# A four-layer graph network on one core: biases on VectorE, edge loads every sixteen steps, waits by fours, early rows

## The chip, the cores and the metric

One core of one Trainium2 chip runs the whole program in one launch. The metric is device time in microseconds (us), the median of the runs shown. An instruction's engine is named as in the profile: PE (TensorE), DVE (VectorE), ACT (ScalarE), POOL (GpSimd), and SP (SyncE, which here only issues transfers, waits and passes semaphores on).

## The reference, cut to what matters

There are 6250 nodes with 256 values each, and 106250 edges (src, dst), sorted by dst. Four layers follow each other, each inside `x = layernorm(x + layer(x))`:

```python
agg = segment_sum(x[src], dst)                       # layer 0 (gin), then two batchnormed products
q = x @ Wq.T + bq ; k = x @ Wk.T + bk ; v = x @ Wv.T + bv      # layer 1, 8 heads
p = exp(sim(q[dst], k[src]) - max) ; agg = segment_sum(p / s[dst] * v[src], dst)
sum3d = segment_sum(edge_attr @ W_sum + b_sum, src)  # layer 2: attributes, summed by src
a_in = mean of (x @ W_in.T)[src] by dst ; a_out = mean of (x @ W_out.T)[dst] by src   # layer 3, then a GRU cell
```

What matters below is: the gather and sum by dst of layer 0; q, k, v with their biases; the weighted sum of v in layer 1; and the edge rows sorted by src, which layer 2 sums.

## The kernel before, in words

Nodes are padded to 49 windows of 128, edges to 832 chunks of 128. A sum by dst is a product of a one-hot matrix (DVE, L200, four of them at a time) with 128 rows on PE. A chunk that crosses a border of windows takes two products, so a pass over the edges has 880 steps, a fixed number; which window a step belongs to is read from a table at run time. Four steps are a quad, eight chunks an oct, and rings hold sixteen steps (`U`).

The stages run one after the other, each ended by a barrier of all engines:

- `step_tables` makes the tables of steps. POOL waits for DVE's chunk numbers (L343) and then gathers 14 blocks of dst and src numbers (L287). SP loads the last column of dst, all of x, the numbers src_p and, fourth, src_cols (L251).
- `first_gather` gathers x[src], one chunk for each indirect transfer on POOL (L583, 832 of them), into a ring of sixteen. SP waits for each row of the ring, passes it on to PE as `s_here` (L142), and eight chunks later passes on that PE has used a chunk (`relay_used`). PE first clears eight banks of PSUM (L175) and then adds the steps up (L617). Beside it `bin_positions` finds the place of every edge in the order by src, first by counting and in the second half by ranks (L440, L442).
- `gin_mlp` and `gin_close_and_project` finish layer 0 and compute q, k and v. In the latter each window takes, on PE, a transpose (L1098), q with its bias (L1108, L1110), and k and v with theirs (L1112, L1114), each bias as a three-row bf16 product. ACT copies q (L1142) and k, v (L1148) out of PSUM. POOL scatters edge rows by src beside it (L1296).
- `edge_scores` and `softmax_weights` make the weights.
- `weighted_sums` loads the v rows of the edges a quad at a time (`v_edge`, SP, L1506), multiplies them by the weights on DVE (L1569) and adds them up on PE (L1549). Beside it POOL scatters the last 55 octs of edge rows to `bin_rows` (L1529). For these SP loads an oct into one of six slots (`load_late`, L1498); it waits until the oct that lay there is scattered. SP is one queue, so what it issues later waits with it. Where the loads of octs lie among the v loads is set by `WS_PACE`.
- `attr_sums` sums the edge attributes by src (L1779); its first loads need all the scatters. `attend_close` ends layers 1 and 2. `last_gathers` gathers for layer 3, first by dst as in `first_gather` (L2218, 832 chunks), then by src over 880 steps. `gru_close` ends the program.

The order of SP's queue around the change is set by these lines:

```python
for s in range(0, STEPS, QUAD):
    if s >= U:
        sp.wait_ge(s_weight, s + QUAD - U)
    sp.dma_start(ring[:, u:u + QUAD, :], k.v_edge[...])
    for n in range(s // WS_PACE, (s + QUAD) // WS_PACE):
        if WS_SLOTS + n < late:
            load_late(WS_SLOTS + n)
```

Of the kernel before, what the change touches and what calls it, by code (L numbers as in the profile page):

```python
# [6 lines left out]
BF16 = mybir.dt.bfloat16  # L7
# [15 lines left out]
U = 16  # L23
# [34 lines left out]
WS_PACE = 12  # L58
# [80 lines left out]
def relay_chunk(nc, sp, lasts, row, c, s_row, row0, s_here, s_sum, s_used):  # L139

    sp.wait_ge(s_row[c % U], row0 + 16 * (c // U + 1))
    sp.sem_inc(s_here, 1)  # L142
    if c >= BEHIND:
        lasts = relay_used(nc, sp, lasts, row, c - BEHIND, s_sum, s_used)
    return lasts


def relay_used(nc, sp, lasts, row, c, s_sum, s_used):

    if c % U == 0:  # L150
# [52 lines left out]
def step_tables(nc, k, dst_rows, src_rows, x_rows):  # L203
# [4 lines left out]
    with ExitStack() as ctx:  # L208
# [28 lines left out]
         s_turn, s_tab, s_dve, s_place, s_lasts) = sems(  # L237
            nc, k, "t_last", "t_x", "t_const", "t_ident", "t_lastf", "t_lastb", "t_count", "t_ended", "t_wps",
            "t_chunk", "t_gat", "t_rel", "t_rows", "t_turn", "t_tab", "t_dve", "t_place", "t_lasts")
# [3 lines left out]
        @block.sync  # L243
        def _(sp):

            sp.dma_start(last_i[:, :], dst_rows[:, P - 1:P].rearrange("c o -> o c"),
                         allow_slow_non_contiguous=True).then_inc(s_last, 16)
            sp.dma_start(k.X, x_rows.rearrange("(w p) d -> p w d", p=P)).then_inc(s_x, 16)

            sp.dma_start(k.src_p, k.src_rows).then_inc(s_x, 16)  # L250
            sp.dma_start(k.by_chunk, k.src_cols).then_inc(s_x, 16)  # L251
            sp.wait_ge(s_lasts, 4)
            sp.dma_start(k.last_row, k.lasts).then_inc(s_x, 16)
            sp.wait_ge(s_rel, 3 * RT)
# [4 lines left out]
            sp.wait_ge(s_x, 64)  # L259

        @block.gpsimd
        def _(pool):
# [20 lines left out]
                               pattern=[[1, P]], channel_multiplier=-1).then_inc(s_const, 1)  # L283
            pool.wait_ge(s_chunk, 1)
# [273 lines left out]
def first_gather(nc, k, table):  # L558

    width = D + 1  # L560
    with ExitStack() as ctx:
        room = Arena(k.side)
        room.take([P, NC], I32)
        ring = room.take([P, U, D + 1])
# [39 lines left out]
        def _(pe):  # L604
# [3 lines left out]
            for s in range(STEPS):  # L608
# [369 lines left out]
def gin_close_and_project(nc, k, a):  # L978

    with ExitStack() as ctx:  # L980
# [3 lines left out]
        three = room.take([3, 3 * D], BF16)  # L984
        ones = room.take([3, P], BF16)
        scratch = Arena(room.region[0:1, room.at:])
        rest = scratch.take([1, 4 * D])[:, 0:3 * D]
        bias = scratch.take([1, 3 * D])
        parts = scratch.take([1, 3, 3 * D], BF16)
# [9 lines left out]
        s_w, s_part, s_res, s_mom, s_root, s_inv, s_new, s_kept, s_zps, s_zt, s_qkv, s_kv, s_b, s_split, s_three = sems(  # L999
            nc, k, *(f"qkv_{n}" for n in ("w", "part", "res", "mom", "root", "inv", "new", "kept", "zps", "zt", "qkv",  # L1000
                                          "kv", "b", "split", "three")))
# [4 lines left out]
        def _(sp):  # L1006
            for n, name in enumerate(("L1_gnn_bq", "L1_gnn_bk", "L1_gnn_bv")):
                sp.dma_start(bias[:, n * D:(n + 1) * D], a[name]).then_inc(s_b, 16)
            sp.dma_start(wq[:, :, :], a["wq_t"].rearrange("(c p) m -> p c m", p=P)).then_inc(s_w, 16)
            sp.dma_start(wkv[:, :, 0:D], a["wk_t"].rearrange("(c p) m -> p c m", p=P)).then_inc(s_w, 16)  # L1010
            sp.dma_start(wkv[:, :, D:], a["wv_t"].rearrange("(c p) m -> p c m", p=P)).then_inc(s_w, 16)
            sp.wait_ge(s_split, 6)
# [17 lines left out]
        def _(dve):  # L1030
            dve.sem_inc(s_new, 2)
            dve.tensor_copy(ones, k.ones[0:3, :]).then_inc(s_split, 1)
            dve.wait_ge(s_b, 48)
# [44 lines left out]
            over_windows(dve, (scale, 2), (residual, 1), (widen, 0), (measure, 1), (shift, 0))  # L1078
# [7 lines left out]
        def _(pe):  # L1086
# [14 lines left out]
            def project(w, slot, nodes):  # L1101
# [6 lines left out]
                pe.matmul(qps[slot][:, 0:D], ones, three[:, 0:D], start=True, stop=False)  # L1108
# [3 lines left out]
                pe.matmul(kps[slot][:, :], ones, three[:, D:], start=True, stop=False)  # L1112
                for c in range(2):
                    ins = pe.matmul(kps[slot][:, :], turned[:, slot, c * P:(c + 1) * P], wkv[:, c, :], start=False,  # L1114
# [6 lines left out]
        def _(act):  # L1121
# [17 lines left out]
            def keep_q(w, slot, nodes):  # L1139

                act.wait_ge(s_qkv, w + 3)
                act.copy(k.side[:, node_window(w)], qps[slot][:, 0:D])  # L1142
# [7 lines left out]
            over_windows(act, (keep, 3), (keep_q, 5), (keep_kv, 5), (root, 1))  # L1150
# [317 lines left out]
def weighted_sums(nc, k):  # L1468

    with ExitStack() as ctx:  # L1470
# [66 lines left out]
        def _(pe):  # L1537
            pe.wait_ge(s_zeros, 1)
            clear_banks(pe, k, sums, zeros, s_sum, s_free)
            for s in range(STEPS):  # L1540
# [7 lines left out]
                pe.wait_ge(s_free, node[s % U] & NODE_BITS)  # L1548
# [172 lines left out]
def attr_sums(nc, k, a):  # L1721
# [3 lines left out]
    with ExitStack() as ctx:  # L1725
# [38 lines left out]
        def _(pe):  # L1764
# [4 lines left out]
            for s in range(STEPS):  # L1769
# [8 lines left out]
                pe.wait_ge(s_free, node[s % U] & NODE_BITS)  # L1778
# [407 lines left out]
def last_gathers(nc, k, a):  # L2186

    with ExitStack() as ctx:
# [33 lines left out]
        def _(sp):  # L2222
# [8 lines left out]
            for c in range(NC - BEHIND, NC):  # L2231
# [11 lines left out]
        def _(pe):  # L2243
# [4 lines left out]
            for t in range(2 * STEPS):  # L2248
# [6 lines left out]
                else:  # L2255
                    chunk_ready(pe, t, node[u], s_here)
# [3 lines left out]
                pe.wait_ge(s_free, (node[u] & NODE_BITS) + turn * NW)  # L2260
# [205 lines left out]
def build(nc, k, a):  # L2466
    with ExitStack() as ctx:
# [27 lines left out]
        k.by_chunk = Arena(k.side).take([P, NC], I32)  # L2495
# [101 lines left out]
```

## Time and profile before

| what | us |
| --- | --- |
| median of 3 runs (lowest, highest) | 6538.02 (6535.26, 6544.29) |
| the profiled execution, its own time | 6541.47 |
| its span in the trace | 6539.5 |
| mean granted clock of PE | 0.787 |
| PE, DVE, POOL busy | 5252.5 (80%), 3133.7 (48%), 4681.5 (72%) |

The stages, by the trace, from the span's start:

| stage | from | to |
| --- | --- | --- |
| step_tables | 0 | 57 |
| first_gather | 58 | 1153 |
| gin_mlp and what follows it | 1159 | 1502 |
| gin_close_and_project | 1502 | 1703 |
| edge_scores, softmax_weights | 1703 | 2925 |
| weighted_sums | 2927 | 3672 |
| attr_sums, attend_close | 3673 | 4137 |
| last_gathers (first half, second half) | 4139 (to 5190) | 6338 (from 5190) |
| gru_close | 6339 | 6530 |

Busy shares over the span mix stages with different limits, so the views below are each read inside one stage. In a group of instructions the number after "idle before" is the time for which the engine did nothing just ahead of them, and the names behind it are what ended that. "issue" means that nothing the profile shows was waited for.

### The profile page before, as it was taken

The page shows a single profiled execution, that of the slowest core. Times are in us where ns is not written, and L with a number is a line of the kernel's source. Part 1 is how long each engine was busy: PE and PEld are TensorE (multiplying, and loading weights), DVE is VectorE, ACT ScalarE, POOL GpSimd, SP SyncE. Part 2 cuts the span into 40 slices and gives each one's busy share as a digit, 9 for nine tenths or more (in the row PEclk, how much of TensorE's full clock was granted, in tenths as well). Part 3 has the DMA queues.
Part 4 walks back from the last instruction along what each step waited for, and adds up shares of the span by engine and source line. Part 5 has one row for each costly group of instructions (what it writes and reads, how often), then busy time and mean ns, then how long its engine had stood idle before and what let it go on. Part 6 is the DMA issues. An engine that isn't in the chain of part 4 may idle for free. (4 is left out here: it accounts for less than half of the span.)

```text
span 6539.5 us, 81592 instructions
## 1 busy us (share of the span) xinstructions
PE 5252.5 (80%) x17807; PEld 2983.2 (46%) x17807; DVE 3133.7 (48%) x6915; ACT 605.9 (9%) x1641; POOL 4681.5 (72%) x4729
## 2 busy tenths in 40 slices
PE   5778888677877877736667887899999989998887
PEld 3444444553433433324445676444444444444443
DVE  2223555574577777784556888311111133333327
ACT  0000000363100000010000003200000000000014
POOL 5777777676777777777776255777777777777765
PEclk8777888888876667758888999765655699999969
DMA  5444444544799999947777786433333344444456
GB/s 149 154 153 150 152 153 151 178 122 134 243 316 315 316 316 314 316 126 230 230 227 249 220 231 178 129 105 105 104 105 105 110 135 134 134 135 134 133 115 193
DMA packets 692973, 1176.79 MB, mean 180 GB/s; under 512 B 104194, under 2 KB 477553, under 8 KB 692426
## 3 DMA queue, kind: packets, MB, share of 16 engines
q0 software_dynamic: 224288, 633.55, 32.4%
q1 hardware_dynamic: 468156, 537.80, 25.8%
q8 instruction: 217, 3.56, 0.2%
q14 instruction: 202, 1.65, 0.1%
q10 hardware_dynamic: 110, 0.23, 0.0%
HBM read 876.99 MB, written 294.19 MB: 179 GB/s over the span
## 5 line engine op out<-in xcount | busy, mean ns | idle before, releaser
L2261 PE MATMUL l_sums<-big 128*128 (+1 forms) x3520 | 1597.2, 545 | 174.0 <-DMA big<-x_rows,place_tab 108.4
L200 DVE TENSOR_TENSOR big<-iota_row,dst_tab 128x512 f32<-128x512 f32 x660 | 457.2, 693 | 1640.9 <-PE l_sums L2261 853.5
L2218 POOL DMA_INDIRECT big<-x_rows,place_tab x880 | 865.1, 983 | 268.1 <-issue 242.2
L1182 POOL DMA_INDIRECT big<-kv_rows,idx_tab x880 | 832.0, 945 | 274.8 <-issue 228.2
L583 POOL DMA_INDIRECT big<-in_x,big x832 | 833.6, 1002 | 269.6 <-issue 244.6
L2218 POOL DMA_INDIRECT big<-x_rows,idx_tab x832 | 796.9, 958 | 261.1 <-issue 249.8
L1236 PE MATMUL es_q<-big 128*128 x1760 | 770.3, 572 | 180.8 <-DVE big L1255 177.1
L617 PE MATMUL l_sums<-big 128*128 x1760 | 711.5, 529 | 206.5 <-SPq L142 161.0
L2261 PEld LDWEIGHTS l_sums<-big 128*128 128x128 f32 x3520 | 722.1, 245 | 330.9 <-issue 300.0
L1549 PE MATMUL ws_sums<-big 128*128 128x264 f32 x1760 | 512.1, 452 | 223.7 <-DVE big L1569 219.5
L1236 PEld LDWEIGHTS es_q<-big 128*128 128x128 f32 x1760 | 397.2, 264 | 503.9 <-issue 477.4
L1296 POOL DMA_INDIRECT bin_rows<-staging,place_tab x392 | 460.6, 1175 | 203.9 <-issue 115.2
L617 PEld LDWEIGHTS l_sums<-big 128*128 128x128 f32 x1760 | 372.5, 245 | 505.8 <-issue 474.8
L1549 PEld LDWEIGHTS ws_sums<-big 128*128 128x128 f32 x1760 | 380.3, 224 | 356.5 <-issue 283.5
L1255 DVE TENSOR_TENSOR big<-es_q,big 128x256 f32<-128x256 f32 x880 | 371.1, 423 | 315.7 <-DMA big<-kv_rows,idx_tab 242.6
L183 PEld LDWEIGHTS l_spare<-ones 128*1 128x1 bf16 x1760 | 139.2, 79 | 838.0 <-issue 838.0
L1529 POOL DMA_INDIRECT bin_rows<-big,place_tab x288 | 330.4, 1147 | 87.8 <-issue 87.8
L1569 DVE TENSOR_TENSOR big<-big,sims 128x1024 f32<-128x1024 f32 x220 | 268.4, 1220 | 187.2 <-DMA big<-v_edge 186.3
L1260 DVE TENSOR_REDUCE sims<-big 128x8 f32<-128x256 f32 x880 | 355.4, 409 | 0.0
L200 DVE TENSOR_TENSOR big<-iota_row,bin_tab 128x512 f32<-128x512 f32 x220 | 152.4, 693 | 403.8 <-PE l_sums L2261 403.6
L183 PE MATMUL l_spare<-ones 128*1 128x1 bf16 x1760 | 288.8, 164 | 0.0
L1779 PE MATMUL as_sums<-sims 128*128 128x129 f32 x1760 | 246.2, 289 | 38.7 <-issue 19.1
(310 smaller groups left out, 5607.2 us busy)
## 6 DMA issues: line engine op xcount, KB each, us to landing
v_edge<-big SPq DMA_DIRECT2D x880, 128.0 KB, 4.3
big<-v_edge SPq DMA_DIRECT2D x220, 512.0 KB, 5.8
bin_rows<-big SPq DMA_DIRECT2D x110, 520.0 KB
sims<-bin_rows SPq DMA_DIRECT2D x110, 520.0 KB, 4.3
staging<-in_edges SPq DMA_DIRECT2D x68, 520.0 KB, 4.1
gate_rows<-big SPq DMA_DIRECT2D x49, 512.0 KB, 3.2
big<-gate_rows SPq DMA_DIRECT2D x49, 512.0 KB, 3.4
big<-in_edges SPq DMA_DIRECT2D x36, 520.0 KB, 4.4
```

The costliest lines, as they stand in the source:

```text
L183: pe.matmul(spare, ones[:, 0:1], ones[:, 0:1], start=True, stop=True)
L200: return dve.tensor_tensor(out, rows, columns.unsqueeze(2).to_broadcast([P, QUAD, P]), ALU.is_equal)
L583: pool.indirect_dma_start(ring[:, u, 0:D], None, table, bass.IndirectOffsetOnAxis(ap=k.by_chunk[:, c:c + 1], axis=0)).then_inc(s_row[u], 16)
L617: pe.matmul(sums[:, bank_of(node[u], width)], onehot[:, u % HALF, :], flat[:, bass.ds(slot_of(s, node[u], D + 1), width)], start=False, st ...
L1182: pool.indirect_dma_start(ring[:, u, :], None, k.kv_rows, bass.IndirectOffsetOnAxis(ap=k.idx[:, s:s + 1], axis=0)).then_inc(s_row[u], 16)
L1236: pe.matmul(qps[u % 4][:, 0:D], onehot[:, u % HALF, :], query[:, bass.ds(block_at[u] * D, D)], start=True, stop=True).then_inc(s_q, 1)
L1255: dve.tensor_tensor(prod[:, u % 2, :], qps[u % 4][:, 0:D], ring[:, u, 0:D], ALU.mult).then_inc(s_prod, 1)
L1260: dve.tensor_reduce(k.sims[:, at:at + HEADS], prod[:, u % 2, :].rearrange("p (h d) -> p h d", h=HEADS), AX.X, ALU.add).then_inc(s_sim, 1)
L1296: pool.indirect_dma_start(k.bin_rows, bass.IndirectOffsetOnAxis(ap=k.place[:, c:c + 1], axis=0), k.staging[:, g % 2, j, :], None).then_inc ...
L1549: pe.matmul(sums[:, bank_of(node[s % U], AW)], onehot[:, s % HALF, :], weighted[:, s % HALF, :], start=False, stop=True, skip_group_check= ...
L2218: pool.indirect_dma_start(ring[:, u, :], None, k.x3_rows, bass.IndirectOffsetOnAxis(ap=column, axis=0)).then_inc(s_row[u], 16)
L2261: pe.matmul(sums[:, bank_of(node[u] + turn, D)], onehot[:, u % HALF, :], flat[:, bass.ds(at, D)], start=False, stop=True, skip_group_check ...
```

## The change

It has four parts. First, `step_tables` loads src_cols second on SP, ahead of x, and POOL gathers the first sixteen chunks' rows there, ahead of its 14 gathers of numbers; `first_gather` then starts at chunk 16. Second, PE waits for rows (`s_here`) and for freed banks (`s_free`) once a quad, for the quad's last step, in place of every step, and SP passes on used chunks by fours; in the second half of `last_gathers` only the wait for banks is changed. Third, the biases of k and v are loaded to all partitions and added by DVE, which writes the sum where ACT's copy wrote; PE drops the bias product of k and v, and the bias that is split into three bf16 parts has 256 columns in place of 768. Fourth, `WS_PACE` is 16 in place of 12.

```diff
-WS_PACE = 12
+WS_PACE = U
...
-    if c >= BEHIND:
+    if c >= BEHIND and (c - BEHIND) % QUAD == QUAD - 1:
         lasts = relay_used(nc, sp, lasts, row, c - BEHIND, s_sum, s_used)
...
-    sp.sem_inc(s_used, 1)
+    sp.sem_inc(s_used, QUAD)
...
+            sp.dma_start(k.by_chunk, k.src_cols).then_inc(s_cols, 16)
             sp.dma_start(k.X, x_rows.rearrange("(w p) d -> p w d", p=P)).then_inc(s_x, 16)
             sp.dma_start(k.src_p, k.src_rows).then_inc(s_x, 16)
-            sp.dma_start(k.by_chunk, k.src_cols).then_inc(s_x, 16)
...
+            pool.wait_ge(s_cols, 16)
+            for c in range(U):
+                pool.indirect_dma_start(k.first_ring[:, c, 0:D], None, x_rows, bass.IndirectOffsetOnAxis(
+                    ap=k.by_chunk[:, c:c + 1], axis=0)).then_inc(k.s_row[c], 16)
             pool.wait_ge(s_chunk, 1)
...
-            for c in range(NC):
+            for c in range(U, NC):
                 u = c % U
-                if u % QUAD == 0 and c >= U:
+                if u % QUAD == 0:
                     pool.wait_ge(s_used, c + QUAD - U)
...
-                chunk_ready(pe, s, node[u], s_here)
                 if s % QUAD == 0:
+                    chunk_ready(pe, s + QUAD - 1, node[u + QUAD - 1], s_here)
                     pe.wait_ge(s_hot, s + QUAD)
-                pe.wait_ge(s_free, node[u] & NODE_BITS)
+                    pe.wait_ge(s_free, node[u + QUAD - 1] & NODE_BITS)
...
+            def add_bias(w, slot, nodes):
+                if w == 0:
+                    dve.wait_ge(s_bias, 32)
+                dve.wait_ge(s_qkv, w + 3)
+                if w >= KV_SETS:
+                    dve.wait_ge(s_out[w % KV_SETS], 16 * (w // KV_SETS))
+                dve.tensor_tensor(kv[:, w % KV_SETS, :], kps[slot][:, :], bias_kv, ALU.add).then_inc(s_kv, 1)
-            over_windows(dve, (scale, 2), (residual, 1), (widen, 0), (measure, 1), (shift, 0))
+            over_windows(dve, (scale, 2), (residual, 1), (widen, 0), (measure, 1), (shift, 0), (add_bias, 5))
...
-                pe.matmul(kps[slot][:, :], ones, three[:, D:], start=True, stop=False)
...
-            def keep_kv(w, slot, nodes):
-                if w >= KV_SETS:
-                    act.wait_ge(s_out[w % KV_SETS], 16 * (w // KV_SETS))
-                act.copy(kv[:, w % KV_SETS, :], kps[slot][:, :]).then_inc(s_kv, 1)
```

The same three lines on `s_free` change in `weighted_sums`, `attr_sums` and `last_gathers`.

SP's queue in the middle of `weighted_sums`, before:

```order
L1506 DMA big<-v_edge 128x4x256 x3
L1498 DMA big<-in_edges 128x1040
L1506 DMA big<-v_edge 128x4x256 x3
L1498 DMA big<-in_edges 128x1040
L1506 DMA big<-v_edge 128x4x256 x3
L1498 DMA staging<-in_edges 128x1040
L1506 DMA big<-v_edge 128x4x256 x73
```

and with the change (L1516 is the v load, L1508 the load of an oct):

```order
L1516 DMA big<-v_edge 128x4x256 x4
L1508 DMA big<-in_edges 128x1040
L1516 DMA big<-v_edge 128x4x256 x4
L1508 DMA big<-in_edges 128x1040
L1516 DMA big<-v_edge 128x4x256 x4
L1508 DMA staging<-in_edges 128x1040
L1516 DMA big<-v_edge 128x4x256 x24
```

Four v loads now stand between two loads of octs, and behind the last of these 24 are left in place of 73.

POOL's queue at the end of `step_tables`, before:

```order
L278 AFFINE_SELECT ident<-ident 128x128
L282 AFFINE_SELECT above<-ones 128x128
L287 DMA big<-in_dst,big 128x128
L287 DMA big<-in_src,big 128x128
L287 DMA big<-in_dst,big 128x128
```

and with the change (L287 is now a gather of x rows, L292 the gather of numbers):

```order
L279 AFFINE_SELECT ident<-ident 128x128
L283 AFFINE_SELECT above<-ones 128x128
L287 DMA big<-in_x,big 128x256 x16
L292 DMA big<-in_dst,big 128x128
L292 DMA big<-in_src,big 128x128
```

Sixteen gathers of 128 rows stand ahead of the gathers of numbers.

DVE's queue in the middle of `gin_close_and_project`, with the change (one window; L1092 is the new addition, the others were there before in this order):

```order
L1092 TENSOR_TENSOR sims<-qkv_k,sims 128x512
L1078 RECIPROCAL sims<-sims 128x1
L1082 TENSOR_SCALAR sims<-sims 128x256
L1066 SCALAR_TENSOR_TENSOR sims<-sims,xs 128x256
L1054 TENSOR_TENSOR sims<-big,sims 128x256
L686 BN_STATS sims<-sims 128x6
L689 BN_AGGR sims<-sims 128x2
L1060 TENSOR_TENSOR sims<-sims 128x256
```

The addition is the one instruction that a window gains on DVE.

## Rows read from the trace of the kernel before

**Rows 1.** Windows (us, busy of PE, PEld, DVE, ACT, POOL, clock, DMA share, GB/s), weighted_sums.

```profile
3400.00:3500.00 100.00, 63.08 (x209) 46.28 (x209) 52.42 (x80) 4.56 (x12) 79.58 (x68) 0.83 0.71 226
3500.00:3575.00 75.00, 59.42 (x236) 43.84 (x237) 55.59 (x89) 4.78 (x13) 56.91 (x49) 0.93 0.88 273
```

**Rows 2.** Groups by line, weighted_sums.

```profile
L1529 POOL DMA_INDIRECT bin_rows<-big,place_tab x288 | 330.4, 1147 | 87.8 <-issue 87.8
L1569 DVE TENSOR_TENSOR big<-big,sims 128x1024 f32<-128x1024 f32 x220 | 268.4, 1220 | 187.2 <-DMA big<-v_edge 186.3 <-PE ws_sums L1549 0.5
```

**Rows 3.** Waits of SP's queue, weighted_sums.

```profile
SPq L1498 <- DMA bin_rows<-big,place_tab: 297.2, 32, 11.0
```

**Rows 4.** Timeline of SP (start, length, operation), end of weighted_sums.

```profile
3465.68 0.35 SPq L1498 DMA_DIRECT2D big<-in_edges  x1
...
3477.09 0.35 SPq L1498 DMA_DIRECT2D big<-in_edges  x1
...
3503.47 0.34 SPq L1498 DMA_DIRECT2D staging<-in_edges  x1
3503.86 157.05 SPq L1506 DMA_DIRECT2D big<-v_edge  x73
3673.18 0.35 SPq L1613 DMA_DIRECT2D big<-in_L_gnn_bo  x1
```

**Rows 5.** Timeline of POOL, its last scatter of weighted_sums.

```profile
3570.58 0.97 POOL L1529 DMA_INDIRECT bin_rows<-staging,place_tab  x1 [0.30 <-issue]
```

**Rows 6.** Timeline of PE, one window of gin_close_and_project.

```profile
1602.85 0.38 PE L1098 MATMUL qkv_z<-ident,sims 128*128 128x128 f32 x2
...
1604.44 0.38 PE L1112 MATMUL qkv_k<-sims 3*128 3x512 bf16 x1
1604.75 1.99 PE L1114 MATMUL qkv_k<-sims 128*128 128x512 f32 x4
1606.57 0.38 PE L1098 MATMUL qkv_z<-ident,sims 128*128 128x128 f32 x2
```

**Rows 7.** Groups by line, gin_close_and_project.

```profile
L1296 POOL DMA_INDIRECT bin_rows<-staging,place_tab x150 | 147.8, 985 | 83.6 <-issue 42.6 <-DMA staging<-in_edges 31.5 <-POOLq L113 9.6
```

**Rows 8.** The page's groups by line, the gathers of first_gather.

```profile
L583 POOL DMA_INDIRECT big<-in_x,big x832 | 833.6, 1002 | 269.6 <-issue 244.6
```

**Rows 9.** Timeline of DVE in last_gathers, a 128x512 addition out of PSUM.

```profile
5601.38 0.69 DVE L2140 TENSOR_TENSOR big<-gp_g,big 128x512 f32<-128x512 f32 x1 [3.55 <-PE gp_g L2174]
```

**Rows 10.** Windows as in rows 1, gin_close_and_project.

```profile
1580.00:1680.00 100.00, 100.00 (x324) 48.84 (x323) 57.36 (x189) 43.71 (x135) 69.90 (x72) 1.00 0.50 165
```

**Rows 11.** Timeline of POOL, step_tables.

```profile
24.89 1.12 POOL L287 DMA_INDIRECT big<-in_dst,big  x1 [20.83 <-DVE big L343]
```

**Rows 12.** Timeline of PE and POOL, start of first_gather.

```profile
67.96 6.27 PE L617 MATMUL l_sums<-big 128*128 x14
...
79.93 0.94 POOL L583 DMA_INDIRECT big<-in_x,big  x1 [0.30 <-issue]
```

**Rows 13.** Groups by line, attr_sums.

```profile
L200 DVE TENSOR_TENSOR sims<-iota_row,bin_tab 128x512 f32<-128x512 f32 x220 | 172.7, 793 | 25.2 <-PE as_sums L1779 16.4 <-DVE bin_tab L1792 0.4
```

**Rows 14.** Groups by line, last_gathers (first half).

```profile
L2261 PE MATMUL l_sums<-big 128*128 x1760 | 943.2, 634 | 57.0 <-SPq L142 40.1 <-DVE big L200 7.9 <-issue 5.9
...
L2218 POOL DMA_INDIRECT big<-x_rows,idx_tab x832 | 796.9, 958 | 261.1 <-issue 249.8 <-POOLq L113 8.0 <-SPq L153 3.4
```

**Rows 15.** Windows as in rows 1, middle of last_gathers' first half.

```profile
4500.00:4700.00 200.00, 186.65 (x502) 87.66 (x501) 28.97 (x42) 6.73 (x18) 152.18 (x158) 0.61 0.36 104
```

**Rows 16.** Timeline of PE, two steps of last_gathers' first half.

```profile
4768.99 1.22 PE L2261 MATMUL l_sums<-big 128*128 x2
...
4770.23 1.22 PE L2261 MATMUL l_sums<-big 128*128 x2
```

**Rows 17.** Timeline of PE, a quad of first_gather with sorting beside it.

```profile
900.88 0.53 PE L440 MATMUL bp_spread<-big 128*128 128x392 bf16 x1
...
902.94 3.79 PE L617 MATMUL l_sums<-big 128*128 x8
```

More of the change, by code:

```diff
@@ L561, in first_gather @@
     with ExitStack() as ctx:
-        room = Arena(k.side)
-        room.take([P, NC], I32)
-        ring = room.take([P, U, D + 1])
+        room = k.first_room
+        ring = k.first_ring
         flat = ring.rearrange("p u d -> p (u d)")
@@ L983, in gin_close_and_project @@
         wkv = room.take([P, 2, 2 * D])
-        three = room.take([3, 3 * D], BF16)
+        three = room.take([3, D], BF16)
+        bias_kv = room.take([P, 2 * D])
         ones = room.take([3, P], BF16)
         scratch = Arena(room.region[0:1, room.at:])
-        rest = scratch.take([1, 4 * D])[:, 0:3 * D]
-        bias = scratch.take([1, 3 * D])
-        parts = scratch.take([1, 3, 3 * D], BF16)
+        rest = scratch.take([1, D])
+        scratch.at = 4 * D
+        bias = scratch.take([1, D])
+        parts = scratch.take([1, 3, D], BF16)
         new = room.take([P, 2, D])
@@ L998, in gin_close_and_project @@
         x = k.X.rearrange("p w d -> p (w d)")
-        s_w, s_part, s_res, s_mom, s_root, s_inv, s_new, s_kept, s_zps, s_zt, s_qkv, s_kv, s_b, s_split, s_three = sems(
+        s_w, s_part, s_res, s_mom, s_root, s_inv, s_new, s_kept, s_zps, s_zt, s_qkv, s_kv, s_b, s_split, s_three, s_bias, s_q = sems(
             nc, k, *(f"qkv_{n}" for n in ("w", "part", "res", "mom", "root", "inv", "new", "kept", "zps", "zt", "qkv",
-                                          "kv", "b", "split", "three")))
+                                          "kv", "b", "split", "three", "bias", "q")))
         s_out = sems(nc, k, *(f"qkv_out{n}" for n in range(KV_SETS)))
@@ L1006, in _ @@
         def _(sp):
-            for n, name in enumerate(("L1_gnn_bq", "L1_gnn_bk", "L1_gnn_bv")):
-                sp.dma_start(bias[:, n * D:(n + 1) * D], a[name]).then_inc(s_b, 16)
+            sp.dma_start(bias, a["L1_gnn_bq"]).then_inc(s_b, 16)
             sp.dma_start(wq[:, :, :], a["wq_t"].rearrange("(c p) m -> p c m", p=P)).then_inc(s_w, 16)
@@ L1011, in _ @@
             sp.dma_start(wkv[:, :, D:], a["wv_t"].rearrange("(c p) m -> p c m", p=P)).then_inc(s_w, 16)
+            for n, name in enumerate(("L1_gnn_bk", "L1_gnn_bv")):
+                sp.dma_start(bias_kv[:, n * D:(n + 1) * D], a[name].to_broadcast([P, D])).then_inc(s_bias, 16)
             sp.wait_ge(s_split, 6)
@@ L1107, in project @@
                     pe.wait_ge(s_kv, w - 1)
-                pe.matmul(qps[slot][:, 0:D], ones, three[:, 0:D], start=True, stop=False)
+                    pe.wait_ge(s_q, w - 1)
+                pe.matmul(qps[slot][:, 0:D], ones, three, start=True, stop=False)
                 for c in range(2):
@@ L1111, in project @@
                               stop=(c == 1))
-                pe.matmul(kps[slot][:, :], ones, three[:, D:], start=True, stop=False)
                 for c in range(2):
-                    ins = pe.matmul(kps[slot][:, :], turned[:, slot, c * P:(c + 1) * P], wkv[:, c, :], start=False,
+                    ins = pe.matmul(kps[slot][:, :], turned[:, slot, c * P:(c + 1) * P], wkv[:, c, :], start=(c == 0),
                                     stop=(c == 1))
@@ L1141, in keep_q @@
                 act.wait_ge(s_qkv, w + 3)
[L1142 to L1150 removed]
+                act.copy(k.side[:, node_window(w)], qps[slot][:, 0:D]).then_inc(s_q, 1)
+            over_windows(act, (keep, 3), (keep_q, 5), (root, 1))
 def edge_scores(nc, k):
@@ L2230, in _ @@
                 lasts = relay_chunk(nc, sp, lasts, lasts_row, c, s_row, row0, s_here, s_sum, s_used)
-            for c in range(NC - BEHIND, NC):
+            for c in range(NC - BEHIND + QUAD - 1, NC, QUAD):
                 lasts = relay_used(nc, sp, lasts, lasts_row, c, s_sum, s_used)
@@ L2494, in build @@
         k.lasts = k.place[0:1, :]
-        k.by_chunk = Arena(k.side).take([P, NC], I32)
+        k.first_room = Arena(k.side)
+        k.by_chunk = k.first_room.take([P, NC], I32)
+        k.first_ring = k.first_room.take([P, U, D + 1])
         k.bin_base = k.rel2 = sbuf(nc, ctx, "bin_tab", [P, ROWS])[:, :]
```

21 lines of the change are left out of this document (11 added, 10 removed).

## The prediction

> **What bounds the kernel now.** The stages follow each other behind barriers, so I read each by itself: first the windows, for busy shares and clock; then the groups by line and the waits, for which engine waits for what; then the timeline, for the order in which the waits end. One stage shows a stall that the change touches directly, `weighted_sums`. In its windows no engine is full while octs are loaded, and once the last is, PE does half as many products again in the same time: 209 in 100 us against 236 in 75 us [rows 1]. DVE's multiplication there waits 186.3 us for v rows, and POOL waits for nothing, with only some 0.30 us of issue between two scatters [rows 2]. The v rows are late because of SP: its load of an oct waits until the oct in its slot is scattered, 297.2 us in 32 waits for the slots in `big` alone [rows 3], and the v loads stand behind it in the same queue. So SP goes at POOL's pace, one oct every 11.4 us (3465.68 to 3477.09), and three quads go with each. When the last oct is loaded, at 3503.47, 73 quads are left; they then take 157.05 us, 2.15 us each, and the next stage starts at 3673.18 [rows 4]. POOL's last scatter is issued at 3570.58 [rows 5], 100 us earlier.
>
> The other stages concerned have other bounds. `gin_close_and_project` is bound by PE: from one window's transpose to the next 3.72 us [rows 6], with no gap between its products, while POOL's scatters wait 31.5 us for their loads [rows 7]. The gathers are bound by POOL, whose gaps are nearly all issue [rows 8].
>
> **The change, part by part.**
>
> *An oct every sixteen steps.* Nothing is added; the same loads stand elsewhere on SP. Each blocked load is now followed by four v loads. POOL's pace stays 11.4 us for an oct, and four quads need 4 × 2.15 = 8.6 us, so they fit, and POOL stays the engine that SP waits for. The last oct is still loaded at about 3505. By then 196 quads are issued in place of 147 and 24 are left: 24 × 2.15 = 52 us. Before, the next stage began 3673.18 − 3660.91 = 12 us behind the last of the v loads, so PE would end it at 3505 + 52 + 12 = 3569. POOL ends at 3571.5 as before, and its rows have to land, some 5 us by the oct loads that go out that long behind a scattered oct. So the stage now ends with POOL, at about 3580: **−92 us**. Bounds: not below 3575, which is −97. Above: a scatter takes 8 × 1.46 = 11.7 us for an oct where DVE and the queues are denser (49 in 71.5 us up to 3571.5 [rows 1, 5]) and 1/68 of 100 us = 1.47 elsewhere, which shows no slowing; I allow 5% on 643 us, +32, so −60.
>
> The Trainium skill, "GPSIMD Engine Reference", section "8. Key points", says that GpSimd shares its SBUF interfaces with VectorE and that VectorE instructions with two SBUF inputs contend with it. The multiplication L1569 is of that kind, and it now runs a third denser beside the scatters. By the rule the scatters would stretch and the gain shrink; the rows up to 3575, with DVE at 55.59 of 75 us, do not show it, so I put it among the rivals.
>
> *Biases on DVE.* The bias product of k and v goes: from its start at 1604.44 to the next product's at 1604.75 is 0.31 us on PE, in 48 periods 0.31 × 48 = 15 us [rows 6]. DVE gains an addition of 128x512 out of PSUM, 0.69 us by a like one [rows 9]; it is busy for 57.36 of 100 us now [rows 10], 2.1 us a window, so 2.8, below the new period of 3.41. ACT loses its copy. Who waits: PE's next but one window needs the sum, and DVE's next scaling stands behind the addition, both with a whole period in hand. POOL becomes the near bound: three windows take 10.2 us, and an oct 8 × (0.985 + 0.30) = 10.3 us [rows 7]. The split into three parts has a third of the columns, some 2 us less ahead of the first window. Together **−17**, between 0 (if the addition lands on the path, or POOL's loads do) and −19.
>
> *Early rows.* POOL stands idle for 20.83 us in `step_tables`, until DVE's numbers come [rows 11]. Sixteen gathers take 16 × 1.26 = 20 us and would just fill this, but they need src_cols, behind the load of dst on SP; if that is there at some 9 us, POOL ends at 29, and everything behind it, to the stage's end, shifts by +4 (between +2 and +8). In `first_gather` sixteen chunks less would give 16 × 1.31 = −21 us [rows 8], but only if PE were ready. It is not: its first product starts at 67.96, behind the clearing of the banks, and POOL may write over a row only once PE has used a quad, some 4 steps of 0.9 us later (14 products, 7 steps, in 6.27 us), at 71.7. Before, chunk 16 was issued at 79.93 [rows 12]. So −8 there, and **−4** in all, between +4 and −12.
>
> *Waits by fours.* PE loses some 3300 register instructions. In `attr_sums` PE and DVE take turns, and DVE waits 16.4 us for PE [rows 13]: **−3**, between 0 and −12. In the gathers POOL is the bound [rows 8, 14], so nothing is gained there; PE starts a quad when its last row has come, up to three rows, 3.8 us, later than now, which a ring of sixteen rows should hold. **0**, between −5 and +10.
>
> The sum: −92 − 17 − 4 − 3 = −116, so 6541.5 − 116 = 6425.5 for an execution like the profiled one. That one lies 3.5 us above the median of 6538.0, so I forecast 6422.
>
> **The rivals.**
>
> *(a) PE's clock falls in the gathers, and the kernel ends slower.* With one wait a quad, the idle time of PE comes in one piece, and the clock may stay at 1.2 GHz. For it: in `last_gathers` the granted clock is 0.61 already, with PE busy for 187 of 200 us [rows 15], and a step takes 1.24 us there [rows 16]. All 880 steps at that level take 1091 us, against 832 × (0.958 + 0.30) = 1047 for POOL [rows 14]: +44. In `first_gather` a quad with its rank products takes 2.06 + 3.79 = 5.85 us at that level [rows 17], against 4 × 1.31 × 832/880 = 4.95 for POOL: +0.9 × 104 quads = +94. Together +138, so 6422 + 138 = 6560, slower than before by 22. It decides only if nearly all these quads run at 1.2 GHz; half of them would cost nothing, since POOL covers them. Against it: `weighted_sums` waits by quads already and has 0.83, and 0.93 where it is dense [rows 1].
> The Trainium skill, "TensorE: Matmul & The Clock Gate", section "HAM oscillation — how this bites in real kernels", describes this: waits between groups of products throttle the clock, and each group then starts cold. The 0.61 agrees with it, the 0.93 under quad waits does not.
>
> *(b) The scatters stretch.* If denser v loads and multiplications slow POOL by 5 to 8%, `weighted_sums` ends 32 to 51 us later: 6454 to 6473. For it: a scatter has 1147 ns there [rows 2] and 985 in the quieter stage [rows 7]. Against it: the dense stretch above.
>
> *(c) Early rows and the rest give all they can.* −17 more for early rows, −9 in `attr_sums`: 6396.
>
> *(d) The pace does nothing.* If v loads, not octs, were what SP waited for, the quads would still come at 3.8 us, and only −24 is left: 6514. The waits speak against it [rows 3].
>
> **How the numbers follow.** A measurement of this kernel tells about 0.2%, 13 us, from no change. Forecast (6405 to 6440): 0.62; (b): 0.18; (c): 0.08; (d): 0.04; (a) in full 0.04, and in part, 6440 to 6551, 0.04. So faster 0.93, same 0.03, slower 0.04. The range takes in (b) and (c): 6395 to 6475.
>
> **What would show it.** In the changed profile SP's blocked loads of octs should still come every 11.4 us with four v loads behind each, and the next stage should start some 75 us behind the last of them, with POOL's last scatter, not PE, ending `weighted_sums`. DVE's wait for v rows should fall from 186 us to below 60. The period of `gin_close_and_project` should be 3.4 us. The first gather of numbers should start near 29 us, and `first_gather` should be 8 us shorter. I am wrong if scatters take over 1.55 us, if PE's clock in the gathers falls, or if POOL shows waits for PE there.

## The result and the profile after

The changed kernel takes 6439.8 us (median; 6436.18 to 6443.22) against 6536.7 us before: a ratio of 0.985, 95% interval 0.983 to 0.987, some 97 us faster. The forecast was 6422, between 6395 and 6475. The profiled execution has a span of 6434.2 us, 105.3 less than the one before; it is the fastest of the four, so the stage times below show a little more gain than the medians. One execution further down, the traced one of the changed kernel's second run, fell in a slow state (7019 us at a granted clock of 0.544), and it and its trace are left out.

Where it went, stage by stage: each time runs from one of the first instructions of a stage to that of the next, in the two traces. The second half of `last_gathers` ends here at the start of its last gather, and what follows it stands with `gru_close`.

| stage | before | after | change | forecast |
| --- | --- | --- | --- | --- |
| step_tables | 58.3 | 61.5 | +3.2 | +4 |
| first_gather | 1100.9 | 1087.6 | −13.3 | −8 |
| gin_mlp | 343.4 | 341.4 | −2.0 | 0 |
| gin_close_and_project | 201.6 | 180.5 | −21.1 | −17 |
| edge_scores, softmax_weights | 1223.9 | 1223.8 | −0.1 | 0 |
| weighted_sums | 745.3 | 675.2 | −70.1 | −92 |
| attr_sums, attend_close | 466.1 | 456.2 | −9.9 | −3 |
| last_gathers, first half | 1050.8 | 1057.5 | +6.7 | 0 |
| last_gathers, second half | 1131.9 | 1133.8 | +1.9 | 0 |
| gru_close | 217.3 | 216.7 | −0.6 | 0 |

SP's timeline at the end of `weighted_sums` answers to [rows 4]:

```profile
3473.75 0.34 SPq L1508 DMA_DIRECT2D big<-in_edges  x1
3474.14 3.08 SPq L1516 DMA_DIRECT2D big<-v_edge  x4
3485.70 0.34 SPq L1508 DMA_DIRECT2D staging<-in_edges  x1
3486.09 49.87 SPq L1516 DMA_DIRECT2D big<-v_edge  x24
3569.81 0.34 SPq L1623 DMA_DIRECT2D big<-in_L_gnn_bo  x1
```

Four v loads now follow each load of an oct, 24 are left behind the last, and they are out at 3535.96. The next stage waits until 3569.81, for POOL. The period of an oct is 11.95 us here, where it was 11.41. These are single periods: over the last 40 loads the mean is 12.05 us, and 11.73 before. Counted from the stage's start, the last oct is loaded at 590.9 us in place of 575.4, and the next stage starts 84.1 us behind that load, where the forecast said 75.

The groups by line of the stage answer to [rows 2]:

```profile
L1539 POOL DMA_INDIRECT bin_rows<-big,place_tab x288 | 359.9, 1250 | 87.8 <-issue 87.8
...
L1579 DVE TENSOR_TENSOR big<-big,sims 128x1024 f32<-128x1024 f32 x220 | 268.7, 1221 | 132.3 <-DMA big<-v_edge 123.8 <-PE ws_sums L1559 7.8
```

A scatter holds POOL for 1250 ns where it was 1147. From the first scatter's start to the last's it is 1.521 us a scatter, 1.462 before: 0.059 × 439 = 26 us more, where the stage lacks 22 us of the forecast.

PE's timeline in `gin_close_and_project` answers to [rows 6], and POOL's shows the stage's end:

```profile
1568.83 0.38 PE L1114 MATMUL qkv_z<-ident,sims 128*128 128x128 f32 x2
...
1570.32 1.88 PE L1130 MATMUL qkv_k<-sims 128*128 128x512 f32 x4
1572.04 0.38 PE L1114 MATMUL qkv_z<-ident,sims 128*128 128x128 f32 x2
...
1656.68 1.88 PE L1130 MATMUL qkv_k<-sims 128*128 128x512 f32 x4
```

```profile
1666.44 0.95 POOL L1306 DMA_INDIRECT bin_rows<-staging,place_tab  x1 [0.30 <-issue]
1671.02 0.98 POOL L1192 DMA_INDIRECT big<-kv_rows,idx_tab  x1 [3.63 <-DVEq L1273]
```

The period is 3.21 us, not 3.41. PE starts its last products at 1656.68, and POOL's last scatter, at 1666.44, ends the stage.

POOL's timeline, at the end of the early rows and at the start of `first_gather`, answers to [rows 11, 12]:

```profile
27.15 0.95 POOL L287 DMA_INDIRECT big<-in_x,big  x1 [0.30 <-issue]
28.40 0.94 POOL L292 DMA_INDIRECT big<-in_dst,big  x1 [0.30 <-issue]
...
75.33 1.31 POOL L587 DMA_INDIRECT big<-in_x,big  x1 [29.76 <-SPq L153]
```

The gathers of numbers start 3.5 us later than before, and chunk 16 is gathered at 75.33, after POOL has stood 29.76 us waiting for PE's first quad. The forecast said 29 for the one and 71.7 + 4 for the other.

### The profile page after: what moved, and what is told of

Same layout as the page of the kernel before. It is cut to its first block and busy times, and to the rows that moved or that the text cites. A ratio compares the mean times of both kernels' runs of the same rounds, so it can differ in the third digit from the quotient of the medians.

```text
span 6434.2 us, 73778 instructions
## 1 busy us (share of the span) xinstructions
PE 5124.7 (80%) x17758; PEld 2937.5 (46%) x17758; DVE 3162.2 (49%) x6964; ACT 582.4 (9%) x1592; POOL 4703.4 (73%) x4729
## 3 DMA queue, kind: packets, MB, share of 16 engines
q8 instruction: 196, 3.21, 0.2%
## 5 line engine op out<-in xcount | busy, mean ns | idle before, releaser
L587 POOL DMA_INDIRECT big<-in_x,big x816 | 810.9, 994 | 278.0 <-issue 248.3
L621 PE MATMUL l_sums<-big 128*128 x1760 | 658.7, 514 | 257.5 <-SPq L142 234.0
L1559 PE MATMUL ws_sums<-big 128*128 128x264 f32 x1760 | 481.5, 429 | 162.5 <-DVE big L1579 159.3
L1559 PEld LDWEIGHTS ws_sums<-big 128*128 128x128 f32 x1760 | 351.7, 208 | 293.4 <-issue 233.4
L1539 POOL DMA_INDIRECT bin_rows<-big,place_tab x288 | 359.9, 1250 | 87.8 <-issue 87.8
L1579 DVE TENSOR_TENSOR big<-big,sims 128x1024 f32<-128x1024 f32 x220 | 268.7, 1221 | 132.3 <-DMA big<-v_edge 123.8
L1789 PE MATMUL as_sums<-sims 128*128 128x129 f32 x1760 | 229.9, 281 | 17.4 <-issue 9.4
```

Source lines behind the costliest of these rows:

```text
L587: pool.indirect_dma_start(ring[:, u, 0:D], None, table, bass.IndirectOffsetOnAxis(ap=k.by_chunk[:, c:c + 1], axis=0)).then_inc(s_row[u], 16)
L621: pe.matmul(sums[:, bank_of(node[u], width)], onehot[:, u % HALF, :], flat[:, bass.ds(slot_of(s, node[u], D + 1), width)], start=False, st ...
L1539: pool.indirect_dma_start(k.bin_rows, bass.IndirectOffsetOnAxis(ap=k.place[:, c:c + 1], axis=0), place_of(n)[:, j, :], None).then_inc(s_so ...
L1559: pe.matmul(sums[:, bank_of(node[s % U], AW)], onehot[:, s % HALF, :], weighted[:, s % HALF, :], start=False, stop=True, skip_group_check= ...
```

## The experiments

**The four parts, each alone on the kernel before.**

```diff
-WS_PACE = 12
+WS_PACE = U
```

> Only WS_PACE goes from 12 to 16. Theory (the weighted sums are held up by SP's loads of octs, and the denser v loads stretch POOL's scatters to 1.52 us): the stage gets 70 us shorter, as in the changed kernel, no other stage moves, a scatter takes 1.50 to 1.54 us. Rival 1 (my forecast's term, scatters stay at 1.46): 92 us shorter. Rival 2 (the waits for banks by fours were a part of the gain in this stage): under 55 us.

Measured: 6452.8 us against 6537.7, ratio 0.9875 (0.9859 to 0.9892). In its trace `weighted_sums` takes 651.5 us, 93.8 less than before, a scatter 1.467 us, and the other stages lie within 5 us of before. That is rival 1, my forecast's term, and not the theory: with this part alone the scatters do not stretch. The traced execution is the fastest of its four; by the medians this part is worth 84.9 us.

The second run has the change's edits to `gin_close_and_project` and no others:

```diff
-            over_windows(dve, (scale, 2), (residual, 1), (widen, 0), (measure, 1), (shift, 0))
+            over_windows(dve, (scale, 2), (residual, 1), (widen, 0), (measure, 1), (shift, 0), (add_bias, 5))
...
-                pe.matmul(kps[slot][:, :], ones, three[:, D:], start=True, stop=False)
```

> Only the key and value biases move to VectorE. Theory: gin_close_and_project gets 19 to 23 us shorter, with a period of 3.2 us a window and POOL's scatters ending the stage. Rival (my forecast's term, period 3.41): 17 us shorter, with PE ending the stage.

Measured: 6518.1 us, ratio 0.9967 (0.9955 to 0.9979). The stage takes 181.1 us, 20.5 less: the theory holds.

The third has the early rows only, with src_cols second on SP:

```diff
+            for c in range(U):
+                pool.indirect_dma_start(k.first_ring[:, c, 0:D], None, x_rows, bass.IndirectOffsetOnAxis(
+                    ap=k.by_chunk[:, c:c + 1], axis=0)).then_inc(k.s_row[c], 16)
...
-            for c in range(NC):
+            for c in range(U, NC):
```

> Only the early rows. Theory (POOL's first gather of first_gather is set by PE's first quad): step_tables 3 us longer, first_gather 6 to 9 us shorter, together 3 to 6 us. Rival (part of the 13 us that first_gather lost in the changed kernel is owed to the early rows in another way): 10 us or more together.

Measured: 6535.5 us, ratio 0.9995 (0.9986 to 1.0005). In the trace `step_tables` is 3.3 us longer, `first_gather` 10.5 us shorter, 7.2 together: just over the theory, and far from the 21 us of sixteen gathers.

The fourth has the waits by fours only, in all the stages that the change gives them:

```diff
-                pe.wait_ge(s_free, node[u] & NODE_BITS)
+                    pe.wait_ge(s_free, node[u + QUAD - 1] & NODE_BITS)
```

> Only the waits by fours. Theory 1 (they give back in one stage what they gain in another): attr_sums and attend_close about 10 us shorter, first_gather 4 to 6 us shorter, the first half of last_gathers 5 to 8 us longer, together -5 to -10 us. Theory 2 (they do nothing, and these differences are scatter between executions): within 5 us everywhere.

Measured: 6534.5 us, ratio 0.9995 (0.9985 to 1.0005). In the trace `attr_sums` and `attend_close` take 8.0 us less, `first_gather` 1.6 less, the first half of `last_gathers` 10.3 more, and the whole 8.2 less. Theory 1 holds on the whole, with less in `first_gather` and more in `last_gathers` than it said; by the medians it can't be told from theory 2's nothing. And a scatter of `weighted_sums` takes 1.501 us, though the pace is the old one.

So the longer scatters come with the waits by fours. With these alone, all of it lies behind the last load of an oct, where the v loads flow freely: the first 392 scatters follow each other at 1.452 us (1.458 before) and the last 48 at 1.908 (1.501 before). In the changed kernel both parts are slower than with the pace alone: 1.500 against 1.470 us for the first 392, which makes 12 us, and 1.693 against 1.441 for the last 48, which makes another 12. Windows of 40 or 50 us from behind the last load, one for each kernel; the number behind POOL's busy time is that of its scatters. Before:

```profile
3515.00:3565.00 50.00, 44.20 (x182) 32.43 (x181) 43.42 (x69) 3.56 (x10) 39.94 (x34) 1.00 0.90 277
```

With the pace alone:

```profile
3510.00:3550.00 40.00, 35.91 (x149) 26.59 (x149) 34.64 (x55) 3.04 (x8) 31.58 (x28) 1.00 0.96 305
```

With the waits by fours alone:

```profile
3520.00:3570.00 50.00, 46.67 (x184) 32.84 (x183) 43.55 (x70) 3.80 (x10) 42.38 (x26) 1.00 0.89 273
```

The changed kernel:

```profile
3490.00:3530.00 40.00, 34.68 (x131) 24.77 (x132) 32.70 (x51) 3.04 (x8) 33.90 (x21) 0.96 0.91 287
```

DVE is as busy in all four (0.82 to 0.87 of the time), yet a scatter comes every 1.47 and 1.43 us without the waits by fours, and every 1.92 and 1.90 us with them. The timeline of the changed kernel shows how; of it, the scatters and the multiplications:

```profile
3499.68 1.22 DVE L1579 TENSOR_TENSOR big<-big,sims 128x1024 f32<-128x1024 f32 x1
...
3499.97 1.76 POOL L1539 DMA_INDIRECT bin_rows<-big,place_tab  x1 [0.30 <-issue]
...
3501.95 1.22 DVE L1579 TENSOR_TENSOR big<-big,sims 128x1024 f32<-128x1024 f32 x1
3502.04 1.96 POOL L1539 DMA_INDIRECT bin_rows<-big,place_tab  x1 [0.30 <-issue]
...
3504.01 1.22 DVE L1579 TENSOR_TENSOR big<-big,sims 128x1024 f32<-128x1024 f32 x1
...
3504.30 1.76 POOL L1539 DMA_INDIRECT bin_rows<-big,place_tab  x1 [0.30 <-issue]
```

Each scatter starts within a multiplication and ends 0.83 us behind that multiplication's end (3500.90 and 3501.73; 3503.17 and 3504.00; 3505.23 and 3506.06). With 0.30 us of issue the next one starts 1.13 us behind it, and by then, 1.05 or 0.84 us behind it, the next multiplication has begun. One scatter goes with each quad, in step, where there would be time for one and a half. With the pace alone there are three scatters to two quads; of that timeline, again the scatters and the multiplications:

```profile
3520.88 1.21 DVE L1569 TENSOR_TENSOR big<-big,sims 128x1024 f32<-128x1024 f32 x1
3521.41 1.52 POOL L1529 DMA_INDIRECT bin_rows<-big,place_tab  x1 [0.30 <-issue]
...
3523.23 0.96 POOL L1529 DMA_INDIRECT bin_rows<-big,place_tab  x1 [0.30 <-issue]
...
3523.36 1.21 DVE L1569 TENSOR_TENSOR big<-big,sims 128x1024 f32<-128x1024 f32 x1
...
3524.49 0.96 POOL L1529 DMA_INDIRECT bin_rows<-big,place_tab  x1 [0.30 <-issue]
...
3525.22 1.21 DVE L1569 TENSOR_TENSOR big<-big,sims 128x1024 f32<-128x1024 f32 x1
3525.76 1.51 POOL L1529 DMA_INDIRECT bin_rows<-big,place_tab  x1 [0.30 <-issue]
```

Here the multiplications start 2.48 and 1.86 us apart in turn, 4.34 for two, and one scatter in three is held, that is, lasts until 0.83 us or so behind the multiplication's end. In the changed kernel they start 2.26 and 2.06 apart, about as long for two, and every scatter is held.

**The wait for banks in weighted_sums once a step again, on the changed kernel.**

```diff
-                    pe.wait_ge(s_free, node[s % U + QUAD - 1] & NODE_BITS)
+                pe.wait_ge(s_free, node[s % U] & NODE_BITS)
```

> The changed kernel, with the wait for banks of weighted_sums once a step again; the other waits stay by fours. Theory (the wait by quads lets VectorE's work on a quad recur so evenly that scatters fall in step with the multiplications): weighted_sums takes 648 to 656 us in place of 675, a scatter 1.46 to 1.48 us in place of 1.52, and in the stretch behind the last load of an oct under 1.25 us of busy time in place of 1.57. Rival (the 675 us come from the denser multiplications and loads, however PE waits): 670 to 680 us, 1.51 to 1.53 us.

Measured: 6425.4 us, ratio 0.9825 (0.9811 to 0.9838). `weighted_sums` takes 655.8 us, a scatter 1.477 us, and in the last stretch 1.12 us of busy time: the theory holds. There the multiplications again start 1.86 and 2.48 us apart in turn. Of the 19 us by which the scatters get shorter, 12 lie in the last 48 (1.441 us each) and 7 in the first 392 (1.481). The 7 us are no more than `weighted_sums` varies between the four traces with the old pace, 739.1 to 745.3 us.

**Is it the multiplication or the traffic?** Two runs of one execution each, read by their traces. In the first, VectorE multiplies one step of four:

```diff
+                some = QUAD if s < HALF else 1
...
-                  weight.unsqueeze(3).to_broadcast([P, QUAD, HEADS, HD]), ALU.mult).then_inc(s_weight, QUAD)
+                  weight.unsqueeze(3).to_broadcast([P, some, HEADS, HD]), ALU.mult).then_inc(s_weight, QUAD)
```

> The changed kernel, where from the third quad on VectorE multiplies one step of four by its weights; the other three keep stale values, so the weighted sums are left out in part. Theory (a scatter that meets a multiplication waits for its end): the mean scatter falls from 1.52 to under 1.42 us, and scatters of 1.5 us and more nearly vanish. Rival (the traffic of the v loads slows the scatters): they stay at 1.50 to 1.54 us.

In the second, SP loads one step of four:

```diff
+                some = QUAD if s < U else 1
-                sp.dma_start(ring[:, u:u + QUAD, :], k.v_edge[s * P:(s + QUAD) * P, :].rearrange(
+                sp.dma_start(ring[:, u:u + some, :], k.v_edge[s * P:(s + some) * P, :].rearrange(
```

> The changed kernel, where from the fifth quad on SP loads v rows for one step of four; VectorE multiplies what lies in the ring, so the sums are of stale rows in part. Theory (a scatter that meets a multiplication waits for its end, the traffic is not what slows it): scatters stay at 1.46 to 1.54 us while the share of the DMA engines falls from 0.82 to below 0.6. Rival (the traffic slows the scatters): 1.30 to 1.40 us, and weighted_sums ends below 625 us.

Windows of the two from the middle of the stage, first the quarter of the multiplication:

```profile
3190.00:3290.00 100.00, 80.09 (x301) 61.72 (x300) 43.28 (x114) 6.09 (x16) 77.67 (x74) 0.89 0.93 290
```

then the quarter of the load:

```profile
3190.00:3290.00 100.00, 72.23 (x272) 53.48 (x270) 63.15 (x100) 5.33 (x14) 79.44 (x68) 0.93 0.43 131
```

With short multiplications a scatter takes 1.352 us over the stage, at a DMA share of 0.93; with few loads it stays at 1.517 us, at 0.43. The traffic does not slow the scatters; the multiplication does. The Trainium skill, "GPSIMD Engine Reference", section "8. Key points", names such a contention: GpSimd shares its SBUF interfaces with VectorE and contends with VectorE instructions that have two SBUF inputs. Both runs agree with it, 1.352 us beside short multiplications and 1.517 beside whole ones.

**One oct moved, and last_gathers by steps as well.**

```diff
-EARLY_OCTS = PROJECT_OCTS + 3
+EARLY_OCTS = PROJECT_OCTS + 4
...
-                elif t % QUAD == 0:
-                    chunk_ready(pe, t + QUAD - 1, node[u + QUAD - 1], s_here)
+                else:
+                    chunk_ready(pe, t, node[u], s_here)
...
-                    pe.wait_ge(s_free, (node[u + QUAD - 1] & NODE_BITS) + turn * NW)
+                pe.wait_ge(s_free, (node[u] & NODE_BITS) + turn * NW)
```

> The changed kernel with PE's waits once a step again in weighted_sums and last_gathers, and with one oct more scattered beside softmax_weights (four in place of three), so one less in weighted_sums. Theory: against the changed kernel 24 us less in weighted_sums by the waits and 11 to 12 by the oct, 2 to 4 more in the softmax, 3 to 5 less in the first half of last_gathers: 6400 to 6408 us. Rival (the waits are not what stretches weighted_sums, and the softmax grows by all of the oct's 10 us): 6430 to 6440 us.

Measured: 6427.3 us, ratio 0.9832 (0.9819 to 0.9846). That can't be told from the run with steps in `weighted_sums` alone, and by the median neither the theory nor the rival holds. In the trace, which is of the fastest of five executions (6414.5 to 6437.6 us), the oct takes 6.4 us off `weighted_sums` and puts 3.4 on the softmax; the first half of `last_gathers` takes 1054.3 us, 2 to 4 less.

**The changed kernel and the one with steps, side by side, and the multiplication in halves.**

> The changed kernel as it is, beside the next one on the same chip. If scatters fall in step with the multiplications whenever PE waits by quads, this run has weighted_sums at 670 to 680 us again and a scatter at 1.50 to 1.53 us; if the 675 us were an accident of one execution, 650 to 660 us.

> The changed kernel with the wait for banks of weighted_sums once a step. Theory: 648 to 658 us in weighted_sums, 1.46 to 1.48 us a scatter, and 15 to 20 us less in the median than the changed kernel beside it. Rival (the two differ by chance alone): medians within 5 us.

The changed kernel takes 6433.5 us (6426.6 to 6442.9, five executions), ratio 0.9843 (0.9829 to 0.9856), and its stages are not known; the one with steps 6425.7 us (6424.5 to 6428.9), ratio 0.9828 (0.9814 to 0.9841), with 656.0 us in `weighted_sums` and 1.478 us a scatter. So 8 us lie between the medians, under the 15 to 20 expected and over the rival's 5, and the intervals overlap a little. In the first pair, on two chips, it was 14 (6439.8 and 6425.4). The changed kernel's executions spread over 16 us and the other's over 4. How often scatters fall in step seems to differ from one execution to the next; that was not traced.

> The kernel before this one, with the multiplication of a quad in two instructions of 128x512 in place of one of 128x1024. Theory (a scatter that meets a two-input instruction waits for the end of that instruction): busy times over 1.6 us nearly vanish, the mean scatter falls to 1.40 to 1.44 us, weighted_sums to 625 to 645 us, and the kernel ends 10 to 25 us earlier. Rival (what counts is the share of the time in which VectorE multiplies, and that grows by the second instruction's start): 1.47 to 1.52 us, no gain.

```diff
-                dve.tensor_tensor(weighted[:, s % HALF:s % HALF + QUAD, 0:D]...
+                two = QUAD // 2
+                for t in range(s, s + QUAD, two):
+                    dve.tensor_tensor(weighted[:, t % HALF:t % HALF + two, 0:D]...
```

Measured: 6369.4 us (6363.8 to 6378.3), ratio 0.9738 (0.9725 to 0.9752): 169 us faster than before and 56 faster than the kernel it is made from. The groups by line of its stage:

```profile
L1539 POOL DMA_INDIRECT bin_rows<-big,place_tab x288 | 303.1, 1052 | 87.8 <-issue 87.8
L1581 DVE TENSOR_TENSOR big<-big,sims 128x512 f32<-128x512 f32 x440 | 283.8, 686 | 86.4 <-DMA big<-v_edge 81.5 <-PE ws_sums L1559 4.2
```

VectorE works 283.8 us on it in place of 268.7, and still a scatter takes 1.366 us in place of 1.477 and the stage 607.2 us in place of 656. No scatter is busy for more than 1.6 us. The rival is refuted. The theory has the right direction, and the other sizes lie beyond its range: the scatter under 1.40 us, the stage under 625, and a gain of 56 us where it gave 10 to 25.

**The comparisons in halves as well.**

```diff
+    for t in range(0, QUAD, two):
+        dve.tensor_tensor(onehot[:, at + t:at + t + two, :], rows,
+                          columns[:, s + t:s + t + two].unsqueeze(2).to_broadcast([P, two, P]),
+                          ALU.is_equal).then_inc(s_hot, two)
```

> The kernel with halved multiplications, with the comparisons that make the one-hot matrices in first_gather and weighted_sums in two instructions of 128x256 as well. Theory (a POOL transfer waits for the end of the two-input instruction that it meets): the mean scatter in weighted_sums falls from 1.37 to 1.31 to 1.34 us and the stage from 607 to 580 to 595 us; a gather of first_gather from 1.30 to 1.28 to 1.29 us, 5 to 15 us less there; together 15 to 40 us less than with the multiplications alone. Rival (0.69 us is short enough to hide in a transfer's own time, and the second instruction's start costs VectorE and PE): no gain in either stage, and up to 20 us more where VectorE becomes the bound.

Measured: 6364.2 us (6359.2 to 6372.9), ratio 0.9738 (0.9725 to 0.9752), not to be told from the one before. In the trace `first_gather` takes 17.0 us less, 1072.8, with a gather of 976 ns of busy time in place of 997, while `weighted_sums` takes 611.5, with 1.376 us a scatter: the theory holds in the one stage and the rival in the other.

## Why the prediction was right, and where it was off

- **An oct every sixteen steps (−92).** Right in itself: alone it gave −93.8 in the trace (−84.9 by the medians), with 24 v loads left and POOL ending the stage. In the changed kernel the stage gave −70.1, and the step that failed is "POOL ends at 3571.5 as before", with the reason that the dense stretch "shows no slowing". The dense stretch of the kernel before was measured with PE's waits once a step. With the waits by fours the same density lets scatters fall in step with the multiplications: this makes the 9 us of the miss that lie behind the last load of an oct. The rest lies ahead of that load, in scatters at 1.500 us each. The pace alone has 1.470 there, and the kernel with steps in `weighted_sums` 1.481, so what makes up this part stays open. My own 11.4 us an oct was one period, shorter than the 8 × 1.46 = 11.7 that I give beside it. I priced the two parts apart, and a loss lies between them: by the medians the four parts alone give 84.9 + 19.6 + 2.2 + 3.3 = 110 us, together 97. That the total still came within 11 us of the forecast in the trace is in part luck, since the other stages gave 11 us more than their terms. Rival (b), the stretching scatters, had the right engine and a size of 4% in place of 5 to 8%, but for its cause I had the density, which alone stretches nothing (1.467 us with the pace alone).
- **Biases on DVE (−17).** Right place, term too small: −21.1, and −20.5 alone. I priced the bias product at the 0.31 us between two starts. Its going also shortens the products around it: from the transpose to the k products 1.49 us in place of 1.59 without the 0.31, and from these to the next transpose 1.72 in place of 1.82, so 0.51 in all. By the period alone that were 0.51 × 48 = 24 us. Counted from the stage's start, PE's last products end at 168.1 us in place of 196.9, and POOL's last scatter starts at 175.9 in place of 193.7: POOL, which the forecast named as the near bound, now ends the stage and keeps some of the gain. That the term came near is so in part luck: PE gained more than I priced, and POOL held it back.
- **Early rows (−4).** Right mechanism: POOL waits for PE's first quad, and the gathers of numbers start where forecast. Alone −7.2 in the trace; in the changed kernel the two stages give −10.1. The times of both runs lie too near to no change to say more.
- **Waits by fours (−3 and 0).** The trace gives −9.9 in `attr_sums` and `attend_close`, −8.0 alone; every trace read here has 454.8 to 459.2 us there with these waits, and 464.8 to 466.6 without them. DVE is busy for some 90 of 100 us in place of 88, so the term was mis-sized within its bounds (0 to −12). In the first half of `last_gathers` the gathers take some 7 ns more each (965 against 958 [rows 14]), +6.7 us, which I had bounded at +10. That the waits are the cause is not shown: the trace with the biases alone, which has none of them, takes 1056.0 us there as well, with 963 ns a gather. What holds a gather longer was not tried.
- **Rival (a), the clock.** It did not come about. Windows of `first_gather` and `last_gathers`, of the kernel before:

```profile
700.00:900.00 200.00, 168.81 (x445) 84.70 (x445) 109.97 (x205) 6.76 (x18) 153.60 (x153) 0.82 0.49 152
...
4390.00:4590.00 200.00, 187.26 (x504) 88.27 (x503) 29.16 (x43) 6.73 (x18) 151.57 (x160) 0.61 0.36 105
```

  and of the changed kernel:

```profile
700.00:900.00 200.00, 162.42 (x441) 82.94 (x440) 107.47 (x201) 6.15 (x17) 153.08 (x155) 0.82 0.49 153
...
4390.00:4590.00 200.00, 189.03 (x502) 88.94 (x501) 29.11 (x42) 6.73 (x18) 152.01 (x158) 0.59 0.36 104
```

  The granted clock, a mean over the two levels of 1.2 and 2.4 GHz, is 0.82 and 0.59 under quad waits, where it was 0.82 and 0.61.
- **Rival (d), the pace does nothing,** is refuted by the run with the pace alone. Of rival (c) only `attr_sums` came near, with −9.9 of its −12.
- Of the marks to look for, POOL's last scatter ending `weighted_sums` came as said. The period of an oct was longer (12.05 in place of 11.4), and so was the wait behind the last (84.1 in place of 75); the period of `gin_close_and_project` was shorter (3.21 in place of 3.4). The sign of being wrong, a scatter of over 1.55 us, was not reached at 1.521. One mark was wrong by my own numbers: DVE's wait for v rows could not fall below 60 us, since four quads of 8.6 us in an oct's 11.4 leave it waiting 2.8 us an oct, 137 us in 49 of them. It is 123.8.

## What to carry to other kernels

When a queue alternates a blocked transfer with others, the ratio between them sets the pace of both: count how many of the second kind fit into one period of the first. When POOL is the bound, the length of a single two-input instruction on VectorE matters more than VectorE's total: cutting one 1.22 us instruction into two of 0.69 made POOL's scatters 7% shorter from start to start although VectorE worked longer. It has an end: cutting the comparisons of 0.69 us as well gained nothing more in that stage. And parts of a change that are priced apart can meet in one stage: ask of each whether it alters the rhythm on which another's duration was read.

## What the runs showed of the hardware

A scatter of POOL that starts during an instruction of VectorE with two SBUF inputs ends some 0.8 us or more after that instruction, whether that lasts 1.2 or 14.9 us. In the trace of the kernel before, all 171 scatters that start during a multiplication of `weighted_sums` end at least 0.83 us behind its end; the 193 of that stage that start beside no instruction of VectorE take 0.95 to 0.97 us. An instruction that reads one of its two inputs from PSUM does not hold them. The change's own addition in `gin_close_and_project` is one:

```profile
1604.62 0.68 DVE L1092 TENSOR_TENSOR sims<-qkv_k,sims 128x512 f32<-128x512 f32 x1
1604.89 0.96 POOL L1306 DMA_INDIRECT bin_rows<-staging,place_tab  x1 [0.30 <-issue]
```

All 21 scatters that start well within this addition (0.06 us or more behind its start) take 0.95 to 0.96 us. So the biases on VectorE cost POOL nothing there.

The kernel before showed the holding already, in its softmax. Its timeline there, of which these are rows of DVE's scans and POOL's scatters:

```profile
2842.59 14.82 DVE L1424 TENSOR_TENSOR_SCAN big<-big 128x7040 f32<-128x7040 f32 x1
...
2843.69 14.49 POOL L1296 DMA_INDIRECT bin_rows<-staging,place_tab  x1 [0.30 <-issue]
...
2860.63 14.88 DVE L1445 TENSOR_TENSOR_SCAN big<-big 128x7040 f32<-128x7040 f32 x1
2861.01 15.28 POOL L1296 DMA_INDIRECT bin_rows<-staging,place_tab  x1 [0.30 <-issue]
```

The scans end at 2857.41 and 2875.51, the scatters at 2858.18 and 2876.29, 0.77 and 0.78 us later; a scatter that meets nothing takes 0.96. I had not looked at POOL there, since the change does not touch that stage, and took the bound on the scatters from averages of 1.46 and 1.47 us, in which held and free scatters are mixed. That two engines with fixed periods can lock to each other, one scatter a quad at 1.9 us in place of 1.45, I had not expected at all.
